# A two-layer graph kernel on one core: x fetched in two halves, norms by logarithm, and part of the passage behind the attention moved into it

**Profiler page.** The page is one execution under the profiler, slowest core; times in us unless marked ns, Lnnn a source line. Parts: engine busy times, 40 slices in busy tenths (PEclk is TensorE's granted clock), DMA queues, the critical chain, the costliest instruction groups (busy, mean ns, idle before and its releaser), DMA issues.

```text
span 673.3 us, 11277 instructions
## 1 busy us (share of the span) xinstructions
PE 569.4 (85%) x4123; PEld 348.4 (52%) x4123; DVE 544.2 (81%) x965; ACT 352.8 (52%) x568; POOL 435.7 (65%) x448
## 2 busy tenths in 40 slices
PE   0489999999998679999718988898989999949993
PEld 0245555455453368888617644344445444427883
DVE  1679999999999973678888766899898999985442
ACT  2334544444443542579986226787777788811000
POOL 5849999999998933556305043687786788203663
PEclk9999999999999589999757989999999999988997
DMA  9999891000000000000000041323242333000000
GB/s 148 101 108 108 108 380 51 0 1 1 1 1 1 5 1 17 18 24 17 18 1 21 5 125 46 77 82 103 63 110 72 91 95 98 21 5 13 29 28 18
DMA packets 17797, 37.21 MB, mean 55 GB/s; under 512 B 2570, under 2 KB 8222, under 8 KB 17726
## 3 DMA queue, kind: packets, MB, share of 16 engines
q0 software_dynamic: 7392, 24.32, 20.2%
q1 hardware_dynamic: 10334, 11.98, 5.4%
HBM read 48.72 MB, written 10.45 MB: 88 GB/s over the span
## 4 chain that ended last, share of the span: by engine, by line
PE 35%; POOL 25%; DVE 22%; issue 7%; ACT 7%; DMA 2%; DVEq 0%; POOLq 0%; ACTq 0%; SPq 0%
POOL R L401 23%; PE PSALL L1809 8%; PE PSALL L1708 5%; PE PSALL L1515 5%; DVE ring L1329 4%; DVE ring L1322 4%; ACT AW L629 4%; PE PSALL L1637 3%; PE PSALL L1768 3%; PE PSALL L1441 2%; DVE FR L1329 2%; DVE FR L1322 1%; PE PSALL L1716 1%; PE PSALL L1538 1%; DMA X<-in_x 1%
## 5 line engine op out<-in xcount | busy, mean ns | idle before, releaser
L401 POOL TENSOR_TENSOR R<-R,ring 128x452 f32<-128x452 f32 (+1 forms) x126 | 174.9, 1424 | 5.5 <-ACT ring L560 5.5
L560 ACT ACTIVATE ring<-ring,sm 128x452 f32<-128x452 f32 (+1 forms) x132 | 85.0, 669 | 106.0 <-DVE ring L908 105.9
L913 DVE TENSOR_TENSOR AW<-ring 128x452 bf16<-128x452 f32 (+1 forms) x88 | 105.2, 1196 | 0.0
L1441 PE MATMUL PSALL<-XN 128*128 128x452 f16 (+2 forms) x396 | 99.0, 361 | 5.5 <-issue 4.2
L1708 PE MATMUL PSALL<-AW,R 128*128 128x452 fp8e4 (+1 forms) x348 | 78.4, 357 | 16.6 <-DVE R L1261 10.3
L908 DVE TENSOR_TENSOR ring<-PSALL,AT 128x452 f32<-128x452 f32 (+1 forms) x132 | 78.6, 616 | 3.3 <-PE PSALL L1441 2.9
L463 POOL DMA_INDIRECT AW<-ATd,FR x44 | 55.3, 1258 | 31.7 <-DVE FR L1212 17.1
L1768 PE MATMUL PSALL<-ring,XW 128*128 128x452 bf16 (+1 forms) x300 | 67.7, 360 | 0.9 <-DVE ring L1329 0.9
L1441 PEld LDWEIGHTS PSALL<-XN 128*128 128x128 f16 (+1 forms) x396 | 37.6, 98 | 58.1 <-issue 25.4
L1329 DVE TENSOR_TENSOR ring<-ring 128x904 bf16<-128x904 f32 (+1 forms) x50 | 62.6, 1252 | 0.0
L1515 PE MATMUL PSALL<-R,AT 128*128 128x256 f16 x484 | 61.6, 287 | 0.0
(11 more groups left out here) (262 smaller groups left out, 1035.3 us busy)
## 6 DMA issues: line engine op xcount, KB each, us to landing
AT<-in_adjT POOLq DMA_DIRECT2D x22, 338.5 KB, 32.6
ATd<-AT SPq DMA_DIRECT2D x2, 3723.5 KB, 16.6
XWd<-ring SPq DMA_DIRECT2D x11, 128.0 KB, 1.8
out<-ring SPq DMA_DIRECT2D x21, 64.0 KB, 1.5
AW<-ATd,FR POOLq DMA_INDIRECT x44
X<-XWd,idx POOLq DMA_INDIRECT x22, 2.6
Wt<-in_W SPq DMA_DIRECT2D x1, 64.0 KB, 11.0
X<-in_x SPq DMA_DIRECT2D x1, 0.5 KB, 7.8
```

The source lines that it names most:

```text
L401: i = G.tensor_tensor(ES_, ES_, z, ALU.add)
L560: S.activation(z, z, ACT.Exp, scale=bcol[0:rows, :]).then_inc(s_exp, 1)
L913: V.tensor_tensor(Fl[q % 6][0:rows, 0:w], ring[0:rows, q % 6, 0:w], upper(q, rows, w), ALU.subtract).then_inc(s_low, 1)
L1441: m = TE.matmul(PSALL[0:rows, b, 0:w], lh[:, jt * P:jt * P + rows], rh[:, c0:c0 + w], start=(k == 0), stop=(k == 2))
```

**Starting point.**

| what | value |
|---|---|
| median of 3 runs | 676.37 us (675.48 to 677.48) |
| the profiled execution, its time and its span | 675.03 us, 673.3 us |
| PE busy | 569.4 us (85%) |
| DVE busy | 544.2 us (81%) |
| POOL busy | 435.7 us (65%) |
| ACT busy | 352.8 us (52%) |
| shares of the chain that ended last | PE 35%, POOL 25%, DVE 22%, issue 7%, ACT 7%, DMA 2% |
| POOL's add into the column sums, line 401 | 126 times, 174.9 us busy, 23% of the chain |

**Reference program.**

```python
def layer0(x, adj, alpha, beta):
    deg = jnp.clip(adj.sum(axis=1), 1.0)
    dis = deg ** (-0.5)
    diffusion = (dis[:, None] * adj * dis[None, :]) @ x - x
    norms = jnp.maximum(jnp.linalg.norm(x, axis=-1), 1e-8)
    sim = x @ x.T / (norms[:, None] * norms[None, :])
    attn = jax.nn.softmax(beta * sim * adj, axis=1)
    return diffusion + jax.nn.sigmoid(alpha) * (attn @ x - x)

def layer1(X, A, W, a):
    XW = X @ W
    s_col, s_row = XW @ a[0, :128], XW @ a[0, 128:]
    den = jnp.exp(leaky_relu(s_row[:, None] + s_col[None, :], 0.01))
    num = A @ den
    att = jnp.where(num != 0, den / jnp.where(num != 0, num, 1.0), 0.0)
    return A @ (att @ XW)

x = layernorm(x + layer0(x, adj, alpha, beta))
x = layernorm(x + layer1(x, adj, W, a))
```

**Patch.** x comes in two halves ahead of alpha and beta, and POOL issues the adjacency loads once both halves are there. The norms are the exponential of minus half the logarithm on ACT, with one Newton step on DVE. ACT and DVE share the scaling of the rows, the transposes use four banks, and the flag that chooses the path of the attention is set early. The low part of x (xl) goes from one DVE and one POOL operation to seven on POOL, six of them within the first tile of the attention. The degrees of the last six tiles are counted in tiles 10 to 15 of the attention; the root and xd3 (by ACT) and xp follow within the attention. The last tile's 20 rows are no longer added into ES by POOL: their high parts (copied by ACT) and low parts (by DVE) enter the row sums on PE directly.

```diff
-        ESh, ESl = XN[:, 0:NP // 2].bitcast(BF16)[:, 0:N], XN[:, NP // 2:NP].bitcast(BF16)[:, 0:N]
+        ESh, ESl = EM[:, :].bitcast(BF16)[:, 0:N], AWflat[:, 6 * RW:6 * RW + N]
+        LH, LL = (FR[0:LAST, q * N // 2:(q + 1) * N // 2].bitcast(BF16) for q in range(2))
...
-        SMALL = [(Wt[:, :], W), (ac, a), (kc[:, :], rowk),
-                 (braw, beta.broadcast_to([P, 1])), (araw, alpha.broadcast_to([P, 1]))]
+        SMALL = [(Wt[:, :], W), (ac, a), (kc[:, :], rowk)]
...
+        def whole(jt, c):
+
+            return c in FULL and jt < T - 1
+
+        def low_of(u):
+
+            jt, c = UNITS[u]
+            c0, w = CH[c]
+            return LL[:, c0:c0 + w] if jt == T - 1 else Fl[u % 6][:, 0:w]

...
+        QT = ((0, 6), (6, 5), (11, 6), (17, 5))
+        NE = NU - NC
+        DEGREES = {(t, 0): t for t in range(16)}
+        DEGREES.update({(10 + t, 3): 16 + t for t in range(T - 16)})
+        DEG_NO = {u: n for n, u in enumerate(u for u in UNITS if u in DEGREES)}
+        LOWS = [20 * NC + 1, 20 * NC + 3, NE + 1, NE + 3]
+        XD = 17 * NC + 3
...
-            q(X3, x.rearrange("(t p) d -> p t d", p=P)).then_inc(s_x, 16)
+            for h in range(2):
+                q(X3[:, h * 11:(h + 1) * 11, :],
+                  x[h * 11 * P:(h + 1) * 11 * P, :].rearrange("(t p) d -> p t d", p=P)).then_inc(s_x[h], 16)
+            q(braw, beta.broadcast_to([P, 1])).then_inc(s_beta, 16)
+            q(araw, alpha.broadcast_to([P, 1])).then_inc(s_beta, 16)
...
-            for t in range(4):
-                load_AT(t)
             G.iota(RF[:, 0:P].bitcast(I32), pattern=[[1, P]], base=0, channel_multiplier=0).then_inc(s_iota, 1)
             gp.wait_ge(s_iota, 1)
             G.tensor_copy(iota[:, :], RF[:, 0:P].bitcast(I32)).then_inc(s_iota, 1)
-            gp.wait_ge(s_sq, 2)
-            G.tensor_tensor(nrm, sq, half.broadcast_to([P, T]), ALU.pow).then_inc(s_norm, 1)
-            for t in range(4, T):
+            for h in range(2):
+                gp.wait_ge(s_x[h], 16)
+            for t in range(T):
                 load_AT(t)
             gp.wait_ge(s_xh, 1)
-            G.tensor_tensor(xl[:, 4:T, :], X3[:, 4:T, :], xh[:, 4:T, :], ALU.subtract).then_inc(s_xlrest, 1)
+            G.tensor_tensor(xl[:, 0:4, :], X3[:, 0:4, :], xh[:, 0:4, :], ALU.subtract).then_inc(s_xlfirst, 1)
+
+            def low_rest(k):
+
+                t0 = 4 + 3 * k
+                G.tensor_tensor(xl[:, t0:t0 + 3, :], X3[:, t0:t0 + 3, :], xh[:, t0:t0 + 3, :], ALU.subtract).then_inc(s_xlrest, 1)
             def attention(shifted):
...
-                for u, (jt, c) in enumerate(UNITS):
+                for u, (jt, c) in enumerate(UNITS[:NE]):
...
+                    if jt == 0:
+                        low_rest(c)
...
-            gp.wait_ge(s_esum, NU)
-            gp.wait_ge(s_logit, NU)
+            gp.wait_ge(s_esum, NE)
             G.tensor_copy(ESh, ES[:, 0:N]).then_inc(s_es, 1)
             gp.wait_ge(s_es, 1)
             G.tensor_tensor(ESl, ES[:, 0:N], ESh, ALU.subtract).then_inc(s_es, 1)
...
-            av.wait_ge(s_x, 16)
-            for t0, nt in ((0, 11), (11, 11)):
-                S.activation(xx[:, t0:t0 + nt, :], X3[:, t0:t0 + nt, :], ACT.Square).then_inc(s_square, 1)
-            for g, (t0, nb) in enumerate(GRP):
+            av.wait_ge(s_beta, 32)
+            S.activation(eal, araw, ACT.Exp, scale=-1.0).then_inc(s_ealpha, 1)
+            for h, (t0, nt) in enumerate(QT):
+                av.wait_ge(s_x[h // 2], 16)
+                S.activation(xx[:, t0:t0 + nt, :], X3[:, t0:t0 + nt, :], ACT.Square).then_inc(s_early, 1)
+            av.wait_ge(s_sq, 5)
+            S.activation(deg, sq, ACT.Ln).then_inc(s_norm, 1)
+            av.wait_ge(s_norm, 1)
+            S.activation(rn, deg, ACT.Exp, scale=-0.5).then_inc(s_norm, 1)
+
+            def normal_rows(g):
+
+                t0, nb = GRP[g]
+                av.wait_ge(s_sq, 6)
+                for t in range(t0, t0 + nb):
+                    i = S.activation(AO3[:, t, :], X3[:, t, :], ACT.Copy, scale=rn[:, t:t + 1])
+                i.then_inc(s_early, 1)
+
+            def rows_high(g):
+
+                t0, nb = GRP[g]
                 av.wait_ge(s_xnT, g + 1)
-                S.activation(xnh[:, t0 * P:(t0 + nb) * P], PSALL[:, g % 2, 0:nb * P], ACT.Copy).then_inc(s_xnh, 1)
+                S.activation(xnh[:, t0 * P:(t0 + nb) * P], PSALL[:, g % 4, 0:nb * P], ACT.Copy).then_inc(s_xnh, 1)
+
+            normal_rows(1)
+            rows_high(0)
+            normal_rows(4)
+            for g in range(1, 6):
+                rows_high(g)
             S.activation(xh, X3, ACT.Copy).then_inc(s_xh, 1)
-            av.wait_ge(s_w, W_IN)
-            S.activation(eal, araw, ACT.Exp, scale=-1.0).then_inc(s_ealpha, 1)
+
+            def scaled_rows(t0, nt):
+
+                av.wait_ge(s_dis, 4)
+                for t in range(t0, t0 + nt):
+                    S.activation(xd3[:, t, :], X3[:, t, :], ACT.Copy, scale=dup[:, t:t + 1]).then_inc(s_xd, 1)
+
+            def scaled_high(k):
+
+                t0, nt = SL[k]
+                av.wait_ge(s_xd, t0 + nt)
+                S.activation(xp[:, t0:t0 + nt, 0, :], xd3[:, t0:t0 + nt, :], ACT.Copy).then_inc(s_xphi, 1)
...
-                    if (jt, c) == (T - 1, 1):
+                    if (jt, c) == (16, 1):
                         av.wait_ge(s_dis, 1)
                         S.activation(dup, dis, ACT.Ln).then_inc(s_dis, 1)
                         av.wait_ge(s_dis, 2)
                         S.activation(root0, dup, ACT.Exp, scale=-0.5).then_inc(s_dis, 1)
-                for k, (t0, nt) in enumerate(SL):
-                    av.wait_ge(s_xd, k + 1)
-                    S.activation(xp[:, t0:t0 + nt, 0, :], xd3[:, t0:t0 + nt, :], ACT.Copy).then_inc(s_xphi, 1)
-                av.wait_ge(s_gather, NU)
-                for c in range(0, NC, 2):
+                    if not shifted and 0 <= u - XD < T // 2:
+                        scaled_rows(2 * (u - XD), 2)
+                    if not shifted and 0 <= u - XD - T // 2 < len(SL):
+                        scaled_high(u - XD - T // 2)
+                    if jt == T - 1:
+                        av.wait_ge(s_exp, u + 1)
+                        S.activation(LH[:, CH[c][0]:CH[c][0] + w], upper(u, rows, w), ACT.Copy).then_inc(s_lh, 1)
...
+                for c in range(NC - 1):
                     c0, w = CH[c]
+                    av.wait_ge(s_gather, NE + c + 1)
                     S.activation(AOT[:, c0:c0 + w], PSALL[:, c, 0:w], ACT.Copy).then_inc(s_aotA, 1)
...
+            av.wait_ge(s_rsum, 1)
...
-            for h, (t0, nt) in enumerate(((0, 11), (11, 11))):
-                dv.wait_ge(s_square, h + 1)
+            for h, (t0, nt) in enumerate(QT):
+                dv.wait_ge(s_early, h + 1)
                 V.tensor_reduce(sq[:, t0:t0 + nt], xx[:, t0:t0 + nt, :], AX.X, ALU.add).then_inc(s_sq, 1)
-            dv.wait_ge(s_norm, 1)
-            k = own.step(V.tensor_scalar(nrm, nrm, COS_EPS, 1.0 / XS, ALU.max, ALU.mult))
+            dv.wait_ge(s_sq, 4)
+            V.tensor_scalar(sq, sq, COS_EPS * COS_EPS, None, ALU.max).then_inc(s_sq, 1)
+            dv.wait_ge(s_beta, 32)
+            V.tensor_scalar(bcol, braw, 1.0 / (XS * XS), None, ALU.mult).then_inc(s_bcol, 1)
+            k = own.step(V.tensor_tensor(beta2, braw[0:1, :], braw[0:1, :], ALU.mult))
             dv.wait_ge(s_dve, k)
-            k = own.step(V.reciprocal(rn, nrm))
+            k = own.step(V.tensor_scalar(beta2, beta2, BETA_PLAIN ** 2, None, ALU.is_gt))
             dv.wait_ge(s_dve, k)
-
-            def split_low(g):
+            V.tensor_copy(flag[:, :], beta2).then_inc(s_flag, 1)
+            dv.wait_ge(s_norm, 2)
+            k = own.step(V.tensor_tensor(dis, rn, rn, ALU.mult))
+            dv.wait_ge(s_dve, k)
+            k = own.step(V.tensor_tensor(dis, dis, sq, ALU.mult))
+            dv.wait_ge(s_dve, k)
+            k = own.step(V.tensor_scalar(dis, dis, -0.5, 1.5, ALU.mult, ALU.add))
+            dv.wait_ge(s_dve, k)
+            V.scalar_tensor_tensor(rn, dis, XS, rn, ALU.mult, ALU.mult).then_inc(s_sq, 1)
+            dv.wait_ge(s_sq, 6)
+
+            def normal_rows(g):
+
+                t0, nb = GRP[g]
+                V.tensor_tensor(AO3[:, t0:t0 + nb, :], X3[:, t0:t0 + nb, :],
+                                rn[:, t0:t0 + nb].unsqueeze(2).broadcast_to([P, nb, D]), ALU.mult).then_inc(s_xn, 1)
+
+            def rows_low(g):
+
                 t0, nb = GRP[g]
                 sl = slice(t0 * P, (t0 + nb) * P)
                 dv.wait_ge(s_xnh, g + 1)
-                V.tensor_tensor(xnl[:, sl], PSALL[:, g % 2, 0:nb * P], xnh[:, sl], ALU.subtract).then_inc(s_xnl, 1)
-
-            for g, (t0, nb) in enumerate(GRP):
-                V.tensor_tensor(AO3[:, t0:t0 + nb, :], X3[:, t0:t0 + nb, :],
-                                rn[:, t0:t0 + nb].unsqueeze(2).broadcast_to([P, nb, D]), ALU.mult).then_inc(s_xn, 1)
-                if g:
```

(146 more changed lines are left out.)

67 lines of the change are left out of this document (25 added, 42 removed).

**Estimate beforehand.** It took single steps to bound the beginning, POOL's column sums the attention, and POOL's sums and their split the passage. Gains of 13.5 + 16 - 5 make 24 to 25 us, so 652 us, between 643 and 662.

**After the run.** The edit hardly moved the run time (-0.34%).

The kernel after takes 672.91 us (median of 20 runs, 670.09 to 675.88), the kernel before 675.35 us (20 runs). The ratio is 0.9966, with a 95% interval of 0.9949 to 0.9982: some 2.4 us faster, where 652 us was forecast, some 24 under the 676.37 us known then. The profiled execution has a span of 669.6 us against 673.3, so the two traces differ by 3.7 us.

What follows compares the result with a forecast made beforehand.

Steps and rivals of the forecast that it cites:

- the beginning: Chain of single steps up to the first exponential: it comes at 25 us, 13 to 14 us earlier than 38.60.
- the passage: From POOL's last sum of the 21st tile to the row sums: 12 us instead of 28, 16 us less.
- the attention: Stretch paced by POOL's column sums: loses 5 us, 3 in the first tile, 2 for the root and scaled rows.
- The danger named: In the attention, POOL and DVE slow each other: a unit takes 1.56 instead of 1.36 us, 26 us in all, 678 us.

**Why the prediction was right about the beginning and wrong about the passage.**

The forecast was 652 us, some 24 under the 676.37 us then known of the kernel before, from three terms: 13.5 us gained in the beginning, 5 given back in the attention, 16 gained in the passage. Measured over 20 runs each, the kernel after took 672.91 us and the kernel before 675.35, a ratio of 0.9966 (0.9949 to 0.9982). The direction was right and the size was not; one term failed, the passage.

- **The main cause.** Leaving the last tile's 20 rows out of POOL's sums cost some 10 us instead of bringing 16. With that one part undone and the rest of the change kept, the kernel took 663.86 us against 676.29 before, a ratio of 0.9819 instead of 0.9966.
- **The beginning: right.** The first exponential was forecast at 25 us and stands at 25.26 instead of 38.60. With the beginning alone changed the kernel took 664.61 us against 676.29, and the row sums were read at 223.81 us instead of 236.01. So of the 14.2 us by which the attention started earlier in that run (24.44 us), 12.2 reached the reading of the row sums.
- **The attention: right in sum.** 5 us were forecast to be given back, and the lead of POOL's sums fell from 13.3 to 7.8 us, by 5.6: 3 in the first tile, as forecast, and 3.3 in tiles 17 to 20, where the root and the scaled rows now stand and 2 were forecast, with 0.8 won in between. With the beginning alone, which leaves the root and the scaled rows where they were, nothing was lost behind the first tile. The moved parts paid for themselves: with them kept and the last tile back in the sums, the passage took 20.7 us instead of 24.6, and the kernel as long as with the beginning alone (0.9819 and 0.982).
- **The passage: the step that failed.** The forecast let DVE read the row sums 12 us behind POOL's last sum of the 21st tile, where it put 28 for before. Before it was 25.3 us (the last sum was dated to 208 us and ends at 210.72), and after it is 29.7. The term is a loss of 4.4 us instead of a gain of 16, and these 20.4 us are nearly all that the forecast missed up to the reading of the row sums, which came 3.4 us earlier instead of 24.5. It took "POOL starts its split earlier" for "the row sums come earlier", and asked neither what else runs beside the split nor what stands behind it on PE. Three things stood there.
- **DVE waits behind POOL.** The split now runs while DVE still has the last tile's low parts to make. An operation of 0.61 us took 5.25 us beside POOL's subtraction and ended 0.5 us after it. With the split cut into six column pieces the row sums were read 3.9 us earlier, and the ratio was 0.9909. In the kernel before a DVE operation of 5.42 us, 0.18 us long when POOL is idle, stood beside the same subtraction, but nobody waited for it. The Trainium skill, in "SBUF — State Buffer", section "SBUF: two separate sides", says that GpSimd and a VectorE operation with two inputs in SBUF contend for a port pair that the first of them holds for its whole instruction. The trace agrees: the slow operation has both inputs in SBUF, and the mask, with one operand in PSUM, kept its 0.61 us beside the same subtraction.
- **The row sums cost 5.98 us instead of 1.34.** The 44 new matmuls contract 20 rows and alternate in pairs with those of 128. Ordered so that all of one kind come first, the same 88 took 2.52 us, and the ratio was 0.9895. The Trainium skill, in "TensorEngine Tiling (Array Packing)", section "Key Properties", says that a change of the tiling mode drains the engine; that the 20 rows ran in another mode is not shown by a row here, but the cost of alternating is.
- **PE's own chain behind the gathers.** The first spread of the diffusion over the graph, which ran beside POOL's split before, now stands in line behind the last gathers, which DVE's wait had pushed to 218.66 us, with 2.20 us without a named releaser ahead of it. PE's granted clock was 0.50 to 0.54 there (1.2 GHz for the most part), but it fell so in the kernel before too (0.52 from 219 to 226 us) and is not what sets the two apart. Even with the split in pieces and the row sums grouped (665.66 us against 674.98, ratio 0.9855) the row sums are read at 225.14 us, 22.8 us behind POOL's last sum. With the row sums ahead of the spread as well they come at 222.12, but what waits behind both comes no earlier (236.77 us in both runs). So the 12 us were not to be had by these steps.
- **The danger named.** The forecast's way to the other side was that POOL and DVE slow each other on the moved work. They did, but in the passage, on long operations, and not in the attention, where a unit kept its 1.36 us up to the root.

**What to carry to other kernels.**

When an engine's long operation is moved earlier, list what the other engines do beside it in its new place, not only what waits for its result: here POOL's subtraction of some 5.6 us was harmless beside work of DVE that nobody waited for, and cost 4 us beside a step that PE was waiting for. Cutting POOL's two operations into twelve that do the same work gained these 4 us, though they then took 12.6 us instead of 8.8. And when small matmuls of different row counts go into one sum, order them by row count.

**What the runs showed of the hardware that was not expected.**

- Alternating pairs of matmuls that contract 128 and 20 rows took 5.98 us for 88; grouped, 2.52 us with two small ones around them.
- Where the program leaves the branch of the attention, PE shows 2.2 to 3.9 us of "issue" (waiting for nothing that the profile shows) ahead of its next matmul, and DVE 2.4 to 2.6 us, in the kernel after and in the runs derived from it. In the kernel before, PE's weight load at this place shows 4.3 us of it, beside POOL's last sum and the start of its split. No run took it away, so its cause stays open.
- The same 22 matmuls of a spread take 2.40 us at a granted clock of 1.00, 4.53 us in a stretch with a mean of 0.62 and 4.81 us in one with 0.54. The grouped row sums hardly change with it: 2.52 us at 1.00 and 2.67 us at 0.50.
